# One layer of attention and routed experts on 8 cores: the projections before the attention are staged in another order

### What does this kernel compute?

```python
xn = layernorm(x)                                  # x: (8, 4096, 1024) f32
Q = xn @ Wq.T + bq;  K = xn @ Wk.T + bk;  V = xn @ Wv.T + bv      # D = 1024
attn = softmax((Q @ K.T) / 32)                     # full, no mask, one head
chosen = argmax(xn @ gate_w.T)                     # 8 experts, one per token
ffn = xn + expert_w[chosen] @ xn
out = x + attn @ V + ffn
```

### What was edited?

M comes first: the loads of Wq and Wk are issued ahead of Wv, and the first six of M's 16 pieces are accumulated side by side in six banks of PSUM, in the order in which the rows of the weights arrive. After that every one of the 32 tiles is treated alike: the transposes of tile i+3, V of tile i, and, from tile 4 on, two pieces of Q'. The last eight pieces of Q' stand between the first eight score steps. Statistics are taken in pairs of tiles, six tiles ahead of the step, and the logarithm and exponential of a pair are one instruction each. The tiles of x have 11 buffers instead of 9. The dot products begin when the bias has been computed; those of the first four tiles and of the last four go gate by gate, so that the gates of experts 4 to 7 are loaded one by one as the earlier ones are done with. A term that depends on bk and the query is computed (256 matmuls with one column each, `cterm`) and goes into the shift of the softmax.

```diff
-NXR = 9
+NXR = 11
@@ GpSimd: loads
-                    g.dma_start(wv_b[:, dc * D:(dc + 1) * D], ...
-                g.dma_start(bqb[:], bqc_h).then_inc(ld_bq, 16)
-                g.dma_start(gwb[:], gwrep[0]).then_inc(ld_g[0], 16)
-                for dc in range(NDC):
-                    ... wq_b ... ld_wq / wk_b ... ld_wk
+                for dc in range(NDC):
+                    ... wq_b ... ld_wqk[dc] / wk_b ... ld_wqk[dc]
+                for dc in range(NDC):
+                    g.dma_start(wv_b[:, dc * D:(dc + 1) * D], ...
+                x_load(4)
+                g_load(0)
+                x_load(5)
+                g_load(1)
...
                 for i in range(NXR, NT):
-                    g.wait_ge(dv_d, i - NXR + 1)
-                    g.wait_ge(ac_n, i - NXR + 1)
-                    g.dma_start(xr_t(i), x_h[i * 128:(i + 1) * 128, :]
-                                ).then_inc(ld_xp[i % NXR], 16)
+                    x_load(i)
                     if i >= 16:
                         w_cast(i - 16)
...
-                g.wait_ge(dv_d, NT)
-                g.wait_ge(ac_n, NT)
-                g.dma_start(gwb[:], gwrep[1]).then_inc(ld_g[1], 16)
-                for p in range(2):
-                    g.wait_ge(st_q[p], 16 * (NW // 2))
                 for i in range(3):
                     gx_load(i)
+                for e in range(4, E):
+                    g_load(e)
@@ VectorE
+                for j in range(3):
+                    stat(2 * j)
+                    stat(2 * j + 1)
+                    negm(2 * j)
+                    negm(2 * j + 1)
+                v.wait_ge(pe_b, 1)
+                for k in range(NT // 2):
+                    if 2 * k + 6 < NT:
+                        stat(2 * k + 6)
+                        stat(2 * k + 7)
+                    dots(8 * k, 8 * k + 6)
+                    if 2 * k + 6 < NT:
+                        negm(2 * k + 6)
+                        negm(2 * k + 7)
+                    dots(8 * k + 6, 8 * k + 8)
...
-                v.wait_ge(pe_q, 8 * NW)
-                v.wait_ge(ld_g[1], 16)
@@ ScalarE
+                for i in range(NT):
+                    if i + 4 < NT:
+                        xnorm(i + 4)
+                    if 4 <= i + 3 < NT:
+                        te(i + 3)
+                    ve(i)
+                    if i >= 4:
+                        qe(i // 4 - 1, 2 * (i % 4))
+                        qe(i // 4 - 1, 2 * (i % 4) + 1)
+                    if i % 2 == 0 and i + 6 < NT:
+                        rs((i + 6) // 2)
@@ TensorE
-                for i in range(NF - 1):
-                    tp(i + 1)
-                    vproj(i)
-                vproj(NF - 1)
-                t_.wait_ge(ld_wq, 16 * NDC)
-                t_.wait_ge(ld_wk, 16 * NDC)
-                for j in range(2 * NDC):
-                    mprod(j)
...
-                for w in range(4, NW):
-                    for t in range(4):
-                        if 4 * w + t + 1 < NT:
-                            tp(4 * w + t + 1)
-                        vproj(4 * w + t)
-                    for dt in range(NDC):
-                        qproj(w, dt)
+                tp(1)
+                for ec in range(NDC):
+                    t_.wait_ge(ld_wqk[ec], 32)
+                    for j in range(6):
+                        mm = mprod(j, ec)
...
+                for j in range(6, 2 * NDC):
+                    ... mprod(j, ec) ...; tp(2) after j == 8, tp(3) after j == 11
...
+                for i in range(NT):
+                    if 4 <= i + 3 < NT:
+                        tp(i + 3)
+                    vproj(i)
+                    if i == 4:
+                        t_.wait_ge(ac_b, 1)
+                    if i >= 4:
+                        qproj(i // 4 - 1, 2 * (i % 4))
+                        qproj(i // 4 - 1, 2 * (i % 4) + 1)
+                def cterm():
+                    t_.wait_ge(ac_t, NT)
+                    for i in range(NT):
+                        for dc in range(NDC):
+                            mm = t_.matmul(pL[:, i:i + 1], KT_v[:, dc, i * 128:(i + 1) * 128],
+                                           ub[:, dc:dc + 1], ...)
+                    mm.then_inc(pe_c, 1)
@@ the attention steps on TensorE
                     if gi < G:
                         scores(gi)
+                    if gi < NDC:
+                        if gi == 0:
+                            t_.wait_ge(ac_v, NT)
+                        qproj(NW - 1, gi)
+                    if gi == HP:
+                        cterm()
```

More of the change, by code:

```diff
@@ L64, in build_nc @@
     s_w = nc.dram_tensor("s_w", [E * 2 * 128, 4096], BF16, kind="Internal").ap()
-    gwrep = [bass.AP(gw_h.tensor, 4 * D * k, [[0, 128], [1, 4 * D]]) for k in range(2)]
+    gwrep = [bass.AP(gw_h.tensor, D * e, [[0, 128], [1, D]]) for e in range(E)]
     bvrep = bass.AP(bv_h.tensor, 0, [[0, 128], [1, D]])
@@ L84, in build_nc @@
         bp_sb = sb("bp_sb", [128, 8], F32)
+        bkb = sb("bkb", [128, 8], BF16)
+        ub = sb("ub", [128, 8], BF16)
+        bb = sb("bb", [128, 1], F32)
+        cq = sb("cq", [128, NT], F32)
         mv = sb("mv", [128, 2 * NT], F32)
         rstd = sb("rstd", [128, NT], F32)
-        lnv = sb("lnv", [128, 2], F32)
+        lnv = sb("lnv", [128, 4], F32)
         a1 = sb("a1", [128, NT], F32)
@@ L106, in build_nc @@
         wk_b = at("wk_b", [128, NDC * D], BF16, 152)
-        xr = at("xr", [128, NXR * D], F32, 168)
+        xr = [at(f"xr{p}", [128, D], F32, kb) for p, kb in enumerate(
+            [192, 196, 200, 168, 172, 220, 176, 180, 184, 188, 216])]
         xnb = at("xnb", [128, 2 * D], BF16, 204)
@@ L145, in build_nc @@
         ld_c = sem("ld_c")
-        ld_x = [sem(f"ld_x{p}") for p in range(NXR)]
+        ld_x = [sem(f"ld_x{p}") for p in range(4)]
         ld_xp = [sem(f"ld_xp{p}") for p in range(NXR)]
         ld_wv = [sem(f"ld_wv{p}") for p in range(NDC)]
-        ld_wq = sem("ld_wq")
-        ld_wk = sem("ld_wk")
+        ld_wqk = [sem(f"ld_wqk{p}") for p in range(NDC)]
         ld_bq = sem("ld_bq")
-        ld_g = [sem(f"ld_g{p}") for p in range(2)]
+        ld_g = [sem(f"ld_g{p}") for p in range(4)]
+        dv_br = sem("dv_br")
+        dv_k = sem("dv_k")
+        dv_c = sem("dv_c")
+        pe_c = sem("pe_c")
         st_n = [sem(f"st_n{p}") for p in range(2)]
@@ L229, in build_nc, with m_bank, q_bank @@
             ring_v = ring[:].rearrange("p (r k q) -> p r k q", r=NRING // 2, k=4)
+            def m_bank(j):
+                b = j % 6
+                return pS[b - 4][:] if b >= 4 else pO[b // 2][:, (b % 2) * 512:
+                                                              (b % 2 + 1) * 512]
+            def q_bank(w, dt):
+                return pO[dt % 2][:, 0:512] if w == NW - 1 else pS[dt % 2][:]
             def kp(g):
@@ L254, in xr_t @@
             def xr_t(i):
-                return xr[:, (i % NXR) * D:(i % NXR + 1) * D]
+                return xr[i % NXR][:]
+            dot_seq = ([(i, e) for e in range(4) for i in range(4)]
+                       + [(i, e) for i in range(4, NT - 4) for e in range(4)]
+                       + [(i, e) for e in range(4) for i in range(NT - 4, NT)])
             def xnb_t(i):
@@ L273, in _, with x_load, n_store @@
                 sy.dma_start(identb[:], idmb_h).then_inc(ld_c, 16)
-                for i in range(4):
+                def x_load(i):
                     sy.dma_start(xr_t(i), x_h[i * 128:(i + 1) * 128, :]
                                  ).then_inc(ld_x[i], 16)
+                def n_store(i):
+                    sy.wait_ge(ac_n, i + 1)
+                    sy.dma_start(s_xnb[i * 128:(i + 1) * 128, :], xnb_t(i)
+                                 ).then_inc(st_n[i % 2], 16)
                 def v_store(j):
@@ L285, in q_store @@
                     sy.dma_start(s_QT[2 * w:2 * w + 2].rearrange("b p f -> p b f"),
-                                 qt_sb[:, (w % 2) * 4096:(w % 2 + 1) * 4096]
+                                 qt_sb[:, ((w + 1) % 2) * 4096:((w + 1) % 2 + 1) * 4096]
                                  .rearrange("p (b f) -> p b f", b=2)
                                  ).then_inc(st_q[w % 2], 16)
-                for i in range(NT):
[L291 to L308, removed]
+                x_load(0)
+                x_load(1)
+                sy.wait_ge(ld_wqk[4], 32)
+                x_load(2)
+                x_load(3)
+                for i in range(4):
+                    n_store(i)
+                for i in range(NT):
+                    if i + 4 < NT:
+                        n_store(i + 4)
+                    if i % 2 == 1:
+                        v_store(i // 2)
+                    if i % 4 == 3 and i >= 7:
+                        q_store(i // 4 - 1)
+                    if i == 28:
+                        sy.wait_ge(dv_d, 22)
+                        sy.wait_ge(ac_n, 22)
                         sy.wait_ge(st_q[0], 16)
```

(196 more changed lines are left out.)

56 lines of the change are left out of this document (39 added, 17 removed).

### Where does the old version spend its time?

One profiled execution on the slowest core, in us unless ns is written; L12 is line 12 of the kernel. 1 busy time (PEld: TensorE's weight loads), 2 busy tenths in 40 slices (PEclk: granted clock), 3 DMA queues, 4 the chain that ended last, 5 costly groups with the idle time before them and its releaser, 6 DMA issues.

```text
span 1535.9 us, 25039 instructions; the slowest of 8 cores (1520.4 to 1535.9 us)
## 1 busy us (share of the span) xinstructions
PE 1350.5 (88%) x8563; PEld 827.6 (54%) x8714; DVE 931.7 (61%) x1304; ACT 630.0 (41%) x935; POOL 304.9 (20%) x338
## 2 busy tenths in 40 slices
PE   1668986667969999999999999998989999999993
PEld 0333442323556666666666666665656666666541
DVE  1689335654088999999999898443434344434451
ACT  1554343444324444444443433433434344434351
POOL 3001000000010111111111011223333434343441
PEclk8889998988979999999999999999999999999997
DMA  9959949512678597798798575578788968797975
GB/s 215 229 167 171 151 108 160 137 76 76 172 187 235 176 230 200 210 223 217 204 223 203 155 193 133 144 217 188 202 211 240 258 173 220 182 266 212 227 175 112
DMA packets 85194, 287.11 MB, mean 187 GB/s; under 512 B 16462, under 2 KB 16718, under 8 KB 80720
## 3 DMA queue, kind: packets, MB, share of 16 engines
q0 software_dynamic: 45600, 152.09, 45.4%
q1 hardware_dynamic: 39472, 133.42, 29.3%
HBM read 279.42 MB, written 95.94 MB: 244 GB/s over the span
## 4 chain that ended last, share of the span: by engine, by line
PE 64%; DMA 12%; DVE 8%; DVEq 6%; ACT 3%; issue 3%; ACTq 1%; POOL 1%; POOLq 0%; SPq 0%
PE pS L1014 20%; PE pB L1032 11%; PE pA L1032 10%; PE pL L1096 8%; PE pS L965 7%; DVE junk L488 4%; DMA out<-ys,perm_u 3%; DVEq L530 3%; DMA xr<-x 3%; PE pB L943 2%; PE pA L943 2%; DMA gwb<-gw 2%; PE pS L954 2%; DMA out<-o_sb 1%; DMA s_xnb<-xnb 1%
## 5 line engine op out<-in xcount | busy, mean ns | idle before, releaser
L1014 PE MATMUL pS<-qb,KT 128*128 128x256 bf16 x4096 | 491.7, 274 | 5.7 <-ACT ring L874 4.4
L1014 PEld LDWEIGHTS pS<-qb,KT 128*128 128x128 bf16 x4096 | 400.9, 98 | 93.2 <-issue 6.9
L874 ACT ACTIVATE ring<-pS 128x512 f32<-128x512 f32 x256 | 152.8, 597 | 414.2 <-PE pS L1014 393.7
L1032 PE MATMUL pB<-vr,pr 128*128 128x512 bf16 x996 | 299.4, 380 | 4.6 <-ACT o_sb L889 3.2
L1032 PE MATMUL pA<-vr,pr 128*128 128x512 bf16 x937 | 286.6, 380 | 11.8 <-DMA vr<-s_V 6.5
L549 DVE TENSOR_TENSOR em<-em,ring 128x1024 f32<-128x1024 f32 x96 | 117.7, 1226 | 227.4 <-ACT ring L874 200.3
L488 DVE SCALAR_TENSOR_TENSOR junk<-gx,mv,gwb 128x1024 bf16<-128x1024 f32 x128 | 159.4, 1282 | 50.0 <-DMA gx<-x 44.3
L881 ACT ACTIVATE pr<-ring,consts 128x512 bf16<-128x512 f32 x256 | 182.2, 714 | 0.0
L488 DVE SCALAR_TENSOR_TENSOR junk<-xr,mv,gwb 128x1024 bf16<-128x1024 f32 x128 | 159.4, 1282 | 24.9 <-DMA gwb<-gw 18.8
L1032 PEld LDWEIGHTS pB<-vr,pr 128*128 128x128 bf16 x1024 | 99.7, 98 | 126.2 <-issue 7.9
L1096 PE MATMUL pL<-wx,xgT 128*128 128x512 bf16 x616 | 147.6, 380 | 14.0 <-ACT ys L900 9.2
(11 more groups left out here) (115 smaller groups left out, 1016.7 us busy)
## 6 DMA issues: line engine op xcount, KB each, us to landing
vr<-s_V SPq DMA_DIRECT2D x180, 512.0 KB, 13.0
s_w<-ewl POOLq DMA_DIRECT2D x32, 512.0 KB, 15.1
gx<-x POOLq DMA_DIRECT2D x32, 512.0 KB, 10.4
out<-gx POOLq DMA_DIRECT2D x32, 512.0 KB, 7.4
out<-o_sb POOLq DMA_DIRECT2D x32, 512.0 KB
xr<-x POOLq DMA_DIRECT2D x23, 512.0 KB, 11.3
s_xnb<-xnb SPq DMA_DIRECT2D x32, 256.0 KB, 5.1
s_V<-vt SPq DMA_DIRECT2D x16, 512.0 KB, 5.2
```

The source lines that it names most:

```text
L874: s_.activation(ring_p(gi), pS[gi % 2][:], Act.Copy).then_inc(ac_c, 1)
L1014: mm = t_.matmul(pS[gi % 2][:, kk * 256:(kk + 1) * 256], KT_v[:, dc, k * 128:(k + 1) * 128], qb[s % 2][:, dc * 256:(dc + 1) * 256], start= ...
L1032: mm = t_.matmul(pO[q][:, h * 512:(h + 1) * 512], p[:, kk * 256 + q * 128:kk * 256 + (q + 1) * 128], vr[v_place[j]][:, o:o + 512], start=( ...
```

### What were the times without the change?

| | |
|---|---|
| median of 3 runs | 1545.33 us (1535.02 to 1735.6) |
| the profiled execution | 1537.48 us |
| its span, slowest core (core 4) | 1535.9 us |
| spans of the cores | 1520.4 to 1535.9 us |
| granted TensorE clock, mean of a core | 0.955 to 0.966 of full speed |
| TensorE matmul busy | 1350.5 us (88%) |
| VectorE busy | 931.7 us (61%) |
| ScalarE busy | 630.0 us (41%) |
| GpSimd busy | 304.9 us (20%) |
| chain that ended last, by engine | PE 64%, DMA 12%, DVE 8%, DVEq 6% |

### Faster or slower?

The kernel now needs 4.6% less time.

The changed kernel takes 1473.19 us (median of 4 runs) against 1546.38 us for the kernel before: the ratio is 0.9536, 95% interval 0.9476 to 0.9596, so it is 4.6% faster. One run of it, at 1567.61 us, and one of the kernel before, at 1735.6 us, had one die at a lower clock and are not in the ratio; the medians of the other three of each are 1471.14 and 1545.33 us. The profiled execution (1471.14 us, against 1537.48 us for the kernel before) has a span of 1469.6 us on core 6 (cores 1450.1 to 1469.6 us) and a mean granted clock of 0.971 to 0.978.

The account below looks back on a forecast made before the run. TensorE was taken to bound the tiles at 7.5 us each, VectorE just keeping up, and the rest. The first stage ends at 326 instead of 408 us: 1537 - 82 = 1455 us; predicted 1457 us, range 1430 to 1495.

Parts of the forecast that it names:

- The main cause: Before the scores: TensorE idle 53 of first 90 us and 49 of 178 us (tiles 16 to 31), mostly transposes awaiting normalized tiles.
- the early stage: New first stage: Wq, Wk and two tiles take some 46 us; later pieces of M, bias and cold clock bring 75 us.
- the stage's end: End of the stage before the scores: 29 tiles end at 316 us, weight casts add 10, so 326 instead of 408 us.
- Start: First stage done at 75 us, some 12 us for tiles 6 and 7, then 29 tiles counted from 99 us on.
- The two named terms: Before the 29 tiles: 75 us for the new first stage and some 12 us for tiles 6 and 7, loaded last.
- Pace: Each of 29 tiles: TensorE 7.5 us for V, two Q' pieces and transposes; VectorE 7.2 us, so it just keeps up.
- Weight casts in the DMA queues: Casts crowd the queue in the middle of the 29 tiles and add, say, 10 us: 326 instead of 316 us.
- The start of the attention: First score to first product with V: 35 us scores, 14 last Q' pieces, 7 bk term, the same 56 us as before.
- The rest is unchanged: Everything behind the first product with V takes as long as before and is bound by TensorE.
- The strongest way to the other side: Loads of x queue; 29 tiles keep 12 us each; stage ends near 447 us, kernel 1575 us; over 2% slower: 0.02.

### Why was the prediction right, and where single steps of it were off?

The forecast was 1457 us (its sum: 1455) with a range of 1430 to 1495; the kernel takes 1471 us in the profiled execution and 1473 us in the median. The direction and the place were right, and the size came out some 15 us too good.

**The main cause was named rightly, and the runs show it.** The kernel got faster mainly because TensorE no longer stands still in the later tiles until ScalarE has normalized the next one. In tiles 16 to 31 of the kernel before, ScalarE copied out V of a tile, then took the deviation of a later tile and normalized the next, and TensorE's transposes waited for that: 14 waits between 230 and 408 us, 48.4 us in all, 13 of them of 2.5 to 3.3 us. Normalizing one tile earlier in tiles 17 to 31 of the kernel before, and nothing else, took it from 1537.1 to 1489.3 us (-48). Putting the changed kernel back to one tile ahead took it from 1471.1 to 1523.6 us (+52). The whole gain is 66 us in the two profiled executions and 74 us between the medians, so about two thirds of it are this alone.

**M first is the second part.** The prediction priced the early stage only by its new end: with Wq and Wk loaded first, M done and V begun at 75 us. With the loads, M and half of Q' put back behind tile 15 the kernel took 1489.0 us, against 1462.7 us for the same kernel with M first (both without the bk term): 26 us. TensorE idled 56 us of the first 90 there instead of 31. The two parts and the cost of the bk term, some 8 us, add up to 66 us.

**The forecast of the stage's end was right by two errors that cancel.** It had 326 us; the mean of the cores is 321.1 us. That the end came out so close is luck.
- Start: it let V begin at 75 us, lose 12 us on tiles 6 and 7, and reach the 29 equal tiles at 99 us; another 12 us of that it doesn't name. In the trace V of tile 0 begins at 64.72 us, and the transposes of tiles 6 and 7 wait 1.47 and 1.91 us. The two named terms were some 19 us too dear.
- Pace: it had 7.5 us of TensorE for each tile (its terms add up to 7.6), and 7.2 for VectorE (4 x 1.28 and 1.9 are 7.0). The pace held where nothing else interfered: V of successive tiles starts at 259.15, 266.50, 273.86, 281.21 and 288.62 us, 7.4 us apart. VectorE took 13.4 us for two tiles from 70 to 110 us, so it kept up.
- Weight casts in the DMA queues: it had 10 us. With 16 casts moved out of this stage the scores started 26.7 us earlier and the kernel took 1451.7 us. The prediction did not say what would wait; it was the stores of normalized tiles, which took 11 to 25 us each, and with two buffers for these tiles about every second normalization waited for one. The Trainium skill, page "DMA: Bandwidth & Descriptors", section "Issuing engines are not separate DMA queues", says that transfers started by different engines run on the same 16 DMA engines and interleave. The trace agrees: with the casts that GpSimd issues beside them, the stores that SyncE issues landed in 14.6 us, without them in 2.1 us.

**The start of the attention was the mis-sized term.** The forecast let the stretch from the first score to the first product with V stay at 56 us: 35 for scores, 14 for Q' pieces, 7 for the bk term. It took 67 us on core 6, and 65.5 on the mean against 53.0 before. The bk term took 14 us, not 7: its 256 matmuls of one column were 7 us, and two pauses of TensorE among them another 7; the score matmuls behind it ran at the lower clock and took some 2 us more. Without the term the kernel took 1462.7 us; the first product with V came 8.2 us earlier, and in the rest of the time other waits took their place (4.5 us for a maximum of VectorE, 2.0 us for an exponential). The times of that kernel scatter from 1454.8 to 1475.1 us, so that its gain in the total is not measured to better than that.

**"The rest is unchanged" did not hold.** Behind the first product with V the cores took 1073.1 us on the mean, 5.5 us more than before, and core 6, the slowest, took 1084.7 us where the slowest core before had taken 1071.5. On core 6 a part of it is 17.5 us of waiting for the copy of an expert's result, where the slowest core before had waited 9.2 us; on the mean of the cores this wait was 10.0 us before and 11.2 us after, and where the 5.5 us come from stays open. Taken on the slowest cores of the two profiled executions, the 16 us by which the sum was too good are 9 us less for the first stage than forecast, 12 us more up to the first product with V, and 13 us more behind it.

The strongest way to the other side, that each tile keeps its 12 us because loads of x queue up, was there in part: the loads did take 24.4 us instead of 4.2 while the casts ran, but VectorE waited only 1.4 us for them from 90 us on. The tiles waited for stores instead, and the casts cost 27 us, not 120.

### What carries over to other kernels?

When two engines hand tiles to each other, read in their queues what stands between the end of one tile and the start of the next; here one normalization on ScalarE that came a step too late cost about 3 us in each of 15 tiles, and moving it by one step, with the buffers that were already there, gave two thirds of the gain of a large rewrite. After such a move look at once at what sets the pace now: a buffer of two whose store goes through a full DMA queue becomes the next wait, and background transfers that nothing needs yet are then worth moving: here that gave another 19 us. A term of a few hundred tiny matmuls is to be priced by its place in the queue, with its pauses, and not by its columns.

### What did the runs show of the hardware that was not expected?

- Short gaps cost twice. With normalization one tile earlier and 32 us less idle time between 230 us and the first score, the matmuls of that stretch took 14 us less as well, and the mean granted clock went from 0.89 to 0.94. With the casts of expert weights out of the first stage TensorE was busy from 120 to 280 us without a pause at a clock of 1.00; with them there it was 0.93.
- Matmuls of one column, each with its own weights, followed each other every 28 ns (128 in 3.57 us), while one of 512 columns took 216 ns (16 in 3.45 us): far from 512 to 1. The Trainium skill, page "TensorE: Matmul & The Clock Gate", section "Wait — 56ns, not 53.3ns?", has a floor of about 25 ns from start to start, however few the columns. The trace agrees within 3 ns.
- In the 256 one-column matmuls TensorE paused twice, 3.83 and 3.17 us, and waited for no semaphore and no data in the profile. The other cores pause as well (5.5 us in all on core 0, 5.1 us on core 2). What the trace does have in each pause is one transfer of 16 KB on a queue for instructions: it lands at 365.15 us in the first and at 371.97 us in the second, and TensorE goes on 1.4 and 1.3 us later. On all 8 cores there are 15 pauses of over 0.6 us, each with such a transfer that lands 1.0 to 1.6 us before its end. Between the two pauses stand 128 matmuls and 128 weight loads, 256 instructions in 3.6 us. So it looks as if TensorE had run out of loaded instructions; no run tests it. In the 20 us around the pauses the granted clock was 0.58.
